# Latent attention in steps of four heads of both sequences, with 64x64 score products

## The edit

A group is now four heads of both sequences of a tile. The 128 partitions of the scores are two sequences of 64 queries instead of two heads of 64 queries. Each score product takes 64 rows (one head's dimensions), 64 queries and 128 keys; there are eight in a group instead of four of 128 rows, and they go to two banks, by the head's half of the rows. The padded q and its clearing are gone, and q is copied by one instruction over 128 partitions instead of two over 64. The mask goes first, in four products instead of one. The k and v products move 256 weight columns under each sequence's rows instead of 512 under one. With one more bank for the scores, v, the transposed probabilities and the output share one; the product for v (three instructions before, six now) is issued at the end of the first part of a step, behind both transposes into ps_t, instead of between them. ScalarE copies v behind the exponentials, and VectorE copies the output ahead of the normalisation of the probabilities.

```diff
-    kT = m.sb("kT", [P, 2, 4, P])
-
-    q_diag = m.sb("q_diag", [P, 2, 4, 2, P])
-    v = m.sb("v", [P, 4, HALF])
+    kT = m.sb("kT", [P, 2, 2, 2, P])
+
+    qT = m.sb("qT", [P, 2, 4, P])
+    v = m.sb("v", [P, 4, 2, QUARTER])
...
-    ps_kq, ps_s = banks[0:3], banks[3]
-    ps_vp, ps_o, ps_t = banks[5:8]
+    ps_kq, ps_t = banks[0:3], banks[7]
+    ps_vp = ps_o = banks[5]
+    scores = ps_s[:].rearrange("p (r x) -> p r x", r=2)[:, :, 0:2 * P].rearrange("p r (u n) -> p r u n", u=2)
 
...
-    LOADED, READY = 16 * 4, 3
+    LOADED, READY = 16 * 4, 2
 
...
-        pool.memset(q_diag[:], 0.0).then_inc(ready, 1)
...
                 act.wait_ge(q_turned, pair + 1)
                 if pair >= 2:
                     act.wait_ge(scores_done, 2 * (pair - 1))
-                for h in range(2):
-                    r = slice(h * S, (h + 1) * S)
-                    act.activation(q_diag[r, hb, :, :, h * S:(h + 1) * S],
-                                   ps_t[r, :].rearrange("p (u q n) -> p u q n", u=4, q=2),
-                                   ACT.Identity, scale=qk_gain[r, :]).then_inc(q_copied, 1)
+                act.activation(qT[:, hb].rearrange("p u n -> p (u n)"), ps_t[:], ACT.Identity,
+                               scale=qk_gain[:]).then_inc(q_copied, 1)
             else:
                 copy_keys(act, g)
         if live(s, 7, G):
             g, b = s - 7, (s - 7) % 2
-            act.wait_ge(v_made, g + 1)
-            if g >= 4:
-                act.wait_ge(o_made, g - 3)
-            act.copy(v[:, g % 4], ps_vp[:]).then_inc(v_copied, 1)
             act.wait_ge(peaks_done, g + 1)
             if g >= 2:
                 act.wait_ge(probs_normed, g - 1)
             for u in range(4):
-                act.activation(probs[:, b, u], ps_s[:, u * P:(u + 1) * P], ACT.Exp,
+                act.activation(probs[:, b, u], scores[:, u // 2, u % 2, :], ACT.Exp,
                                bias=neg_peak[:, b, u:u + 1],
                                accum_out=sums[:, b, u:u + 1]).then_inc(probs_done, 1)
+            act.wait_ge(v_made, g + 1)
+            if g >= 4:
+                act.wait_ge(o_made, g - 3)
+            act.copy(v[:, g % 4].rearrange("p b n -> p (b n)"), ps_vp[:]).then_inc(v_copied, 1)
...
-            dve.tensor_reduce(neg_peak[:, b], ps_s[:].rearrange("p (u n) -> p u n", u=4), AX.X,
+            dve.tensor_reduce(neg_peak[:, b].rearrange("p (r u) -> p r u", r=2), scores, AX.X,
                               ALU.max, negate=True).then_inc(peaks_done, 1)
+        if live(s, 9, G):
+            g = s - 9
+            t, quarter = g // 4, g % 4
+            dve.wait_ge(o_made, g + 1)
+            if g % 4 == 0 and t >= 2:
+                dve.wait_ge(y_made, t - 1)
+            dve.tensor_copy(oT[:, t % 2, 2 * quarter:2 * quarter + 2].rearrange("p u b n -> p (u b n)"),
+                            ps_o[:, 0:4 * S]).then_inc(o_copied, 1)
...
-            pe.wait_ge(q_copied, 2 * (g // 2 + 1))
+            pe.wait_ge(q_copied, g // 2 + 1)
...
-        if live(s, 7, G):
-            g = s - 7
-            t, half, q = g // 4, (g // 2) % 2, g % 2
-            first = W_KV + INNER + half * HALF
-            if g >= 2:
-                pe.wait_ge(probsT_copied, g - 1)
-            elif g >= 1:
-                pe.wait_ge(v_copied, g)
-            three(pe, ps_vp[:], keys_of(z_h, t, q), keys_of(z_l, t, q), slice(first, first + HALF)).then_inc(v_made, 1)
         if live(s, 9, G):
 
             g, b = s - 9, (s - 9) % 2
             pe.wait_ge(probsT_copied, g + 1)
-            if g >= 1:
-                pe.wait_ge(o_copied, g)
-            for u in range(4):
-                for h in range(2):
-                    mm = pe.matmul(ps_o[h * D1:(h + 1) * D1, u * S:(u + 1) * S],
-                                   v[:, g % 4, u * P + h * D1:u * P + (h + 1) * D1],
-                                   probsT[:, b, u, h * S:(h + 1) * S], start=True, stop=True)
+            for u in range(2):
+                for q in range(2):
+                    for r in range(2):
+                        mm = pe.matmul(ps_o[r * D1:(r + 1) * D1, (2 * u + q) * S:(2 * u + q + 1) * S],
+                                       v[:, g % 4, q, u * P + r * D1:u * P + (r + 1) * D1],
+                                       probsT[:, b, 2 * r + u, q * S:(q + 1) * S], start=True, stop=True)
             mm.then_inc(o_made, 1)
...
         if live(s, 5, G) and (s - 5) % 2 == 0:
             turn_keys(pe, s - 5)
+        if live(s, 7, G):
+            g = s - 7
+            t, quarter = g // 4, g % 4
+            first = W_KV + INNER + quarter * QUARTER
+            if g >= 2:
+                pe.wait_ge(o_copied, g - 1)
+            elif g >= 1:
+                pe.wait_ge(v_copied, g)
+            for q in range(2):
+                mm = three(pe, ps_vp[:, q * QUARTER:(q + 1) * QUARTER], keys_of(z_h, t, q), keys_of(z_l, t, q),
+                           slice(first, first + QUARTER))
+            mm.then_inc(v_made, 1)
...
-                b = n % 3
+                out = ps_kq[n % 3]
                 if n >= 3:
                     pe.wait_ge(kq_normed, n - 2)
-                first = (W_KV if keys else W_Q) + half * HALF
-                x_h, x_l = (keys_of(v, t, q) if keys else latents_of(v, t) for v in (z_h, z_l))
-                three(pe, ps_kq[b][:], x_h, x_l, slice(first, first + HALF)).then_inc(kq_made, 1)
+                if keys:
+                    first = W_KV + quarter * QUARTER
+                    for q in range(2):
+                        mm = three(pe, out[:, q * QUARTER:(q + 1) * QUARTER], keys_of(z_h, t, q), keys_of(z_l, t, q),
+                                   slice(first, first + QUARTER))
+                else:
+                    first = W_Q + half * HALF
+                    mm = three(pe, out[:], latents_of(z_h, t), latents_of(z_l, t), slice(first, first + HALF))
+                mm.then_inc(kq_made, 1)
...
-            for u in range(4):
-                pe.matmul(ps_s[:, u * P:(u + 1) * P], q_diag[:, hb, u, q], kT[:, b, u],
-                          start=u == 0, stop=False, skip_group_check=True)
-            pe.matmul(ps_s[:].rearrange("p (u n) -> p u n", u=4)[:, :, context_of(q)], c.ones_b[0:1, :],
-                      mask_row[:, 2 * t + q:2 * t + q + 1, :].broadcast_to([1, 4, S]),
-                      start=False, stop=True, skip_group_check=True).then_inc(scores_done, 1)
+            for q in range(2):
+                rows = slice(q * S, (q + 1) * S)
+                for r in range(2):
+                    pe.matmul(scores[rows, r, :, context_of(q)], c.ones_b[0:1, 0:S],
+                              mask_row[:, 2 * t + q:2 * t + q + 1, :].broadcast_to([1, 2, S]),
+                              start=True, stop=False, skip_group_check=True)
+            for u in range(2):
+                for q in range(2):
+                    for r in range(2):
+                        dims = slice(r * D1, (r + 1) * D1)
+                        mm = pe.matmul(scores[q * S:(q + 1) * S, r, u, :],
+                                       qT[dims, hb, 2 * (g % 2) + u, q * S:(q + 1) * S],
+                                       kT[dims, b, q, u, :], start=False, stop=True, skip_group_check=True)
+            mm.then_inc(scores_done, 1)
...
-        banks = [m.ps(f"bank{i}") for i in range(8)]
+        two_banks = ctx.enter_context(nc.psum_tensor("bank", [P, 1024], F32))
+        banks = [m.ps(f"bank{i}") for i in range(6)]
+        banks[3:3] = [two_banks[:, i * 512:(i + 1) * 512] for i in range(2)]
```

More of the change, by code:

```diff
@@ L931, in experts, with perceiver @@
     return stage
-def perceiver(m, banks, late, c, a, xres, ctx_rows, context_mv, context_rstd, context_rstd_done, w_h, w_l,
+def perceiver(m, banks, ps_s, late, c, a, xres, ctx_rows, context_mv, context_rstd, context_rstd_done, w_h, w_l,
               share, slot, slots_done, sorted_y, experts_out):
-    G, HALF = 4 * NT, INNER // 2
+    G, HALF, QUARTER = 4 * NT, INNER // 2, INNER // 4
     OUT_LAG = 13
@@ L1069, in copy_keys @@
             act.wait_ge(scores_done, g - 1)
-        act.copy(kT[:, g % 2].rearrange("p u n -> p (u n)"), ps_t[:]).then_inc(kT_copied, 1)
+        act.copy(kT[:, g % 2].rearrange("p b u n -> p (b u n)"), ps_t[:]).then_inc(kT_copied, 1)
     def scalar(act, s):
@@ L1165, in vector @@
             dve.bn_stats(stats[:, b, :], xres[:, t, :]).then_inc(norm_steps, 1)
-        if live(s, 9, G):
-            g = s - 9
-            t, half, q = g // 4, (g // 2) % 2, g % 2
[L1169 to L1173, removed]
         if live(s, 4, G):
@@ L1292, in tensor_rest @@
             g = s - 3
-            t, half, q = g // 4, (g // 2) % 2, g % 2
+            t, half, quarter = g // 4, (g // 2) % 2, g % 4
             if g % 4 == 0:
@@ L1313, in tensor_rest @@
             g, b = s - 6, s % 2
-            t, q, hb = g // 4, g % 2, (g // 2) % 2
+            t, hb = g // 4, (g // 2) % 2
             if g % 2 == 0:
-                pe.wait_ge(q_copied, 2 * (g // 2 + 1))
```

(5 more changed lines are left out.)

## The computation

```python
xn = layernorm(ctx); ln = layernorm(latents)        # ctx_1024 and x, 128 wide
q = ln @ Wq                                         # 16 heads x 64
k, v = concat([xn @ Wkv, ln @ Wkv])                 # 128 keys in a sequence
qn = rmsnorm(q, qn_g) * 64 ** -0.5; kn = rmsnorm(k, kn_g)
sim = where(mask, qn @ kn.T, -max)                  # 64 x 128 for each head
out = softmax(sim) @ v                              # 64 x 64 for each head
x = x + tanh(g) * (out @ Wout + bout)
```

## The kernel as it stood

| | |
|---|---|
| median of three runs | 404.0 us |
| profiled execution, time / span of its slowest core | 404.54 us / 402.7 us |
| busy: TensorE, VectorE, ScalarE, GpSimd | 321.2, 275.6, 258.7, 200.9 us |
| chain that ended last, by engine | PE 48%, ACT 18%, issue 12%, DVE 10%, POOL 8% |

### Profiler output for the unedited kernel

How to read it: one execution, slowest core, us unless ns; L and a number is a source line. 1 busy time by engine, 2 the same in 40 slices (tenths; PEclk the granted TensorE clock), 3 DMA queues, 4 the chain that set the end, 5 groups by cost and what they waited for, 6 DMA issues and landing times.

```text
span 402.7 us, 8366 instructions; the slowest of 8 cores (395.3 to 402.7 us)
## 1 busy us (share of the span) xinstructions
PE 321.2 (80%) x2735; PEld 223.3 (55%) x2735; DVE 275.6 (68%) x690; ACT 258.7 (64%) x676; POOL 200.9 (50%) x233
## 2 busy tenths in 40 slices
PE   0779988613999999157699999999999999988752
PEld 0447556401577776024366667676676767665621
DVE  2278756786497787235576867888888986866564
ACT  0468767415466665025989897979989797986232
POOL 4468865214433330257575757757566574621230
PEclk9999988555799999656999999999999999999885
DMA  4622313481122220000000000000000000000000
GB/s 128 199 61 91 98 50 99 119 251 31 44 52 53 55 44 28 26 13 14 2 15 1 15 0 10 6 3 14 2 15 7 2 9 2 7 2 3 7 7 22
DMA packets 12224, 16.16 MB, mean 40 GB/s; under 512 B 1955, under 2 KB 9254, under 8 KB 12182
## 3 DMA queue, kind: packets, MB, share of 16 engines
q1 hardware_dynamic: 9718, 12.53, 10.5%
q0 software_dynamic: 1248, 2.56, 2.8%
q10 hardware_dynamic: 1216, 0.53, 0.5%
HBM read 13.05 MB, written 2.56 MB: 39 GB/s over the span
## 4 chain that ended last, share of the span: by engine, by line
PE 48%; ACT 18%; issue 12%; DVE 10%; POOL 8%; DMA 4%; ACTq 0%; POOLq 0%; DVEq 0%
POOL perceiver_rnorm L1062 5%; PE bank L1284 4%; ACT probs L1100 4%; PE bank L843 4%; PE bank L844 4%; PE bank L845 4%; PE bank L1321 4%; ACT perceiver_q_diag L1085 3%; PE bank L871 2%; PE bank L1242 2%; ACT perceiver_squares L1111 2%; PE bank L1222 2%; DMA ctx_rows<-ctx 2%; PE bank L1210 2%; PE bank L598 2%
## 5 line engine op out<-in xcount | busy, mean ns | idle before, releaser
L1062 POOL TENSOR_TENSOR perceiver_rnorm<-perceiver_square_sums,half_pow 128x8 f32<-128x8 f32 x48 | 83.0, 1737 | 42.7 <-DVE perceiver_square_sums L1205 42.3
L1205 DVE TENSOR_REDUCE perceiver_square_sums<-perceiver_squares 128x8 f32<-128x512 f32 x48 | 31.5, 681 | 32.8 <-ACT perceiver_squares L1111 32.8
L1100 ACT ACTIVATE probs<-bank,perceiver_neg_peak 128x128 f32<-128x128 f32 x128 | 45.5, 372 | 0.4
L823 POOL DMA_INDIRECT experts_rows_blk<-z_out,row_of x23 | 22.2, 965 | 38.2 <-PE bank L853 26.3
L1321 PE MATMUL bank<-perceiver_kT,perceiver_q_diag 128*128 128x128 f32 x256 | 35.4, 281 | 4.0 <-ACT probs L1100 3.3
L1184 DVE SCALAR_TENSOR_TENSOR perceiver_qk_n<-perceiver_rnorm,bank 128x512 f32<-128x512 f32 x48 | 31.8, 680 | 8.8 <-POOL perceiver_rnorm L1062 8.8
L1111 ACT ACTIVATE perceiver_squares<-bank 128x512 f32<-128x512 f32 x48 | 27.7, 619 | 14.2 <-PE bank L1212 14.2
L1321 PEld LDWEIGHTS bank<-perceiver_kT,perceiver_q_diag 128*128 128x128 f32 x256 | 31.1, 191 | 7.2 <-issue 6.3
L1210 PE MATMUL bank<-w_h,perceiver_z_h 128*128 128x512 bf16 x80 | 31.7, 396 | 2.2 <-POOL perceiver_z_l L1056 2.2
L1211 PE MATMUL bank<-w_l,perceiver_z_h 128*128 128x512 bf16 x80 | 31.6, 395 | 0.0
L1212 PE MATMUL bank<-w_h,perceiver_z_l 128*128 128x512 bf16 x80 | 31.6, 395 | 0.0
(11 more groups left out here) (250 smaller groups left out, 886.6 us busy)
## 6 DMA issues: line engine op xcount, KB each, us to landing
attention_raw<-split_w SPq DMA_DIRECT2D x16, 480.0 KB, 3.5
sorted_y<-experts_rows_blk SPq DMA_DIRECT2D x23, 64.0 KB, 1.5
ternary_raw<-tern_w SPq DMA_DIRECT2D x1, 768.0 KB, 6.5
z_out<-z_rows SPq DMA_DIRECT2D x8, 64.0 KB, 3.2
perceiver_w_out<-perc_out SPq DMA_DIRECT2D x1, 512.0 KB
out<-xres SPq DMA_DIRECT2D x8, 64.0 KB, 1.5
experts_rows_blk<-z_out,row_of POOLq DMA_INDIRECT x23, 2.9
ctx_rows<-ctx ACTq DMA_DIRECT2D x1, 320.0 KB, 8.4
```

The source lines that it names most:

```text
L1062: pool.tensor_tensor(rnorm[:, b], square_sums[:, b], c.half_pow[:, 0:8], ALU.pow).then_inc(rnorm_done, 1)
L1100: act.activation(probs[:, b, u], ps_s[:, u * P:(u + 1) * P], ACT.Exp, bias=neg_peak[:, b, u:u + 1], accum_out=sums[:, b, u:u + 1]).then_in ...
L1205: dve.reduce_sum(square_sums[:, b], squares[:, b].rearrange("p (h d) -> p h d", d=D1), AX.X).then_inc(reduced, 1)
```

## A guess before measuring

TensorE was taken as the bound of the latent attention. Per tile 1.6 + 0.4 - 1.1 - 0.4 = 0.5 us gained, 4 us over eight, plus 3 us for the ends and hidden waits: 397 us, between 387 and 407.

## On the chip

The edit cost 0.63% of the run time.

The changed kernel takes 405.8 us (median of 14 runs, 402.9 to 422.94) and the kernel before, on the same chip, 403.11 us (401.5 to 418.91). The ratio is 1.0063 with a 95% interval of 1.0036 to 1.009: slower by about 2.5 us, where 397 us was forecast. The ratios here and in the experiments are of runs in the faster of the chip's two states alone, so they differ a little from those of the medians beside them. The profiled execution of the changed kernel has a span of 402.6 us on its slowest core, which alone would show no difference to the 402.7 before.

The account below looks back on a forecast made before the run.

Parts of the forecast that it names:

- the four quadrants of the array: Score products on TensorE: eight 64x64 products were expected to overlap and take 0.65 us a step.
- the forecast saving of 0.4 us a step: Score products on TensorE: 1.06 us a step was to become 0.65, saving 1.6 us a tile.
- The wait for q: TensorE's 0.22 us stall in each even step, behind two copies of q, nearly goes with one copy: 0.4 us a tile.
- The added waits: In odd steps TensorE waits on the shared bank, 1.1 us a tile, and transposes wait for v's copy, 0.4 a tile.
- the forecast size of 0.55: Product for v in odd steps waits for VectorE's 0.41 us copy of the output, 0.55 us with its latencies.
- eight equal tiles: Latent attention: a net gain of 0.5 us a tile was counted over eight tiles as 4 us.
- a shorter chain at the ends: Filling and draining: 3 us of gain added for the shorter chain there and for waits hidden by a tile's other work.

## Looking back

### Why the prediction was wrong

**The main cause.** The forecast was 397 us; 405.8 were measured, inside the range given (387 to 407) but on the other side of the kernel before, which took 403.1 beside it. The change takes work off TensorE, and the order in which the products for v were issued gives more than that back in waits. In the kernel before, the product for v (0.65 us) stood between the transposes of q and those of the keys, which use one bank in turn, and in other steps ahead of the output projection, which uses that bank too. It covered ScalarE's copies out of that bank. The change puts it behind both users. With that move alone (and ScalarE's copy of v, which follows it, put behind the exponentials), the kernel before went from 404.2 to 420.6 us, a ratio of 1.0361, and TensorE's waits rose from 0.22 to 0.87 us ahead of the transposes of the keys, twice a tile, and from 0.34 to 0.99 ahead of the projection, each by the 0.65 us of the product; a tile went from 23.84 to 26.26 us. No run moved ScalarE's copy by itself.

**The sum as it came out.** In ratios to the kernel before: the new order of the products and copies and the shared bank, with the old scores, +3.78%; the 64x64 products with the narrower k and v products -1.06% (from two ratios whose intervals overlap a little); the single copy of q -2.09%; together +0.63%, which is the changed kernel. In microseconds, times 404: +15.3 - 4.3 - 8.4 = +2.5 or 2.6.

**What bounds it.** Forecast was that TensorE's work sets the time and that work taken off shows. It was so before (22.83 of 23.84 us of a tile) and ceased to be so after: 22.09 us busy of 24.83.

**The score products.** That the four quadrants of the array work at once was right: eight products of 64x64 over 128 columns took 0.60 us from first start to next start, where one after the other at the old rate they would take about 2.1. By the Trainium skill, TensorEngine Tiling (Array Packing), Key Properties, different tiles can load weights and multiply in parallel, and the trace agrees: 0.60 us. But the forecast saving of 0.4 us a step was mis-sized, as it compared these products alone. The mask rose from 0.21 us in one product to 0.23 in four, and the transposes of the probabilities ahead of it from 0.43 to 0.53 us, from the first start to the next instruction's. From the start of those transposes to whatever follows the scores and the mask it was 1.63 us with the old products and is 1.36 with the new (305.73 to 307.09 us in the changed kernel's trace), so 0.27 us a step, 1.1 a tile and not 1.6; and six narrower products for k or v take 0.66 us for 0.65. The same section of the Trainium skill says that a change of tiling mode drains the engine; the 0.10 us more ahead of the mask would fit that. The kernel before shows the same 0.10 us where a product over the whole array stands ahead of one over half of its columns: a third product for v took 0.31 us to the next start there (287.98 to 288.29 us), and 0.22 ahead of another product over the whole array. No run here isolates the reason. By the Trainium skill, TensorEngine Tiling (Array Packing), Gotcha 1, different row tiles cannot access one bank at the same time, which would be why the scores need two; no run here tried them in one.

**The wait for q.** Forecast was that the 0.22 us stall ahead of the transposes of the keys nearly goes with a single copy of q, 0.4 us a tile gained. It went to 0.16 only. The copy is half as long (0.69 instead of 1.39 us), and what covered it is gone as well. With two copies put back in the changed kernel the stall was 0.87 us and the time 415.9 us: the single copy does not gain on the kernel before, it pays for the order.

**The added waits.** This is the step that failed. The forecast charged 1.1 us a tile to the bank that v, the probabilities and the output now share, in every second step, and 0.4 to the transposes' wait for the copy of v. In the changed kernel a projection or the transposes of the next input stand between the output and the product for v in just those steps and hide the bank's wait. With the order of the changed kernel and the old scores, giving the output its own bank changed a tile by 0.08 us (418.96 us against 419.64). What came instead was 0.99 us ahead of the projection and 0.53 us ahead of the transposes of the ternary hidden rows, and neither was in the sum, nor was the 0.65 us by which the wait ahead of the keys would have grown without the single copy: I followed the bank that the change made common and not the bank that had been common all along. Putting the product for v back ahead of the projection alone took 2.9 us off the changed kernel (403.5 us), and then the shared bank's wait of 0.53 us did appear, at the forecast size of 0.55.

**Filling and draining.** The forecast counted eight equal tiles and added 3 us of gain for a shorter chain at the ends. Neither holds. The steady tile is 1.0 us longer, but only two of the intervals between projections are longer by that much, and the five ahead of the drain cost 2.3 us together: in the first two the wait ahead of the ternary hidden rows does not occur yet, and the second projection waits 0.29 us and not 0.99. The filling did gain: 70.8 us instead of 72.3 up to the first projection, on the median core. (The latent attention also began 2.7 us earlier on the median core of that execution, 166.1 us instead of 168.8; in the six other variants it began at 164.6 to 169.2 us, so this is not put down to the change.) The drain lost 2.2 us: the last three projections spread over 23.12 us and not 20.93. Waits of 0.53 us for the copy of the output, twice, and of 0.72 and 0.77 for the copy of v are new there, and one for the ternary stage rose from 0.63 to 1.76 us, while another, for its input, fell from 2.31 to 0.83. On the median core the stage is 1.5 us shorter up to the first projection and 3.6 us longer from there to the last (4.4 us on the slowest cores), near the 2.5 us measured.

### What to carry to other kernels

An instruction in a program order does two jobs, its own and that of filling the time in which its neighbours' operands are copied: before moving one, list what was issued between each pair of users of a common bank, and charge the move with as much of the copy as it covered. Check by the idle time ahead of those users and not by busy time, as TensorE's busy time fell here by 10.5 us while the kernel grew slower. And when a buffer becomes shared, the buffers that others have shared all along want the same look, since the order has to change for them too.

### What the runs showed that I had not expected

- A copy out of PSUM over 64 partitions costs as much as over 128: two of 64x512 took 1.39 us together, one of 128x512 took 0.69. That one merge was worth some 8 us of 404, twice what the 64x64 score products and the rest of the change gave.
- A saving is priced by where it falls. The second copy of q lengthened TensorE's waits by 1.42 us a tile and the steady tile by 0.7, as other waits shrank meanwhile; in the first tiles, where those waits did not stand, it cost 1.40 us.
- With VectorE's copy of the output put behind the normalisation, the steady tiles were 0.3 to 0.5 us shorter and the run was not: up to the first projection it took 1.8 us more, and in the drain TensorE waited 1.02 and 1.34 us for that copy instead of 0.53. On the profiled core the granted clock there was also 0.83, so how much of the 411.0 us is the clock's stays open.
